# A gated edge network with segment sums: TensorE's loop over two chunks, two edge buffers, node features added into the sums, and a fold in column halves

## The edit

TensorE's loop body covers two chunks and runs twice as often; the last four chunks stay outside it. Two edge buffers take turns (two more serve only the first two chunks), so a chunk's load starts when the `first` of two chunks before is done. Node features come transposed, one block of 128 nodes per four chunks; GpSimd scales them by four and adds them to `sums` (the messages carry a factor of two), and VectorE's centring of them goes. The fold multiplies 64 columns of `sums` at a time by a 128x64 matrix into half of the partitions, over eight PSUM banks, inside the branch that skips the sweep. ScalarE squares from PSUM and copies every second group out of it; VectorE normalises the other groups straight from PSUM, and GpSimd those that were copied. The square-root function is called once ahead of the fold. At the start the order of loads, the clamping of the starts and the making of the bias rows differ.

```diff
-NODE_LOADS = 7
-SCALE = D // 2
+TURN = 2
+SLOTS = 2 * TURN
 ZEROS = SUM_COLS // 3, SUM_COLS * 2 // 3
...
+        fold_done, y_copied = sem("fold_done"), sem("y_copied")
+        squared, summed, std_ready, rstd_ready = sem("squared"), sem("summed"), sem("std_ready"), sem("rstd_ready")
+        normed, direct_normed = sem("normed"), sem("direct_normed")
         stored = sem("stored")
         def folded(f):
-            return p_second[f // 2 % 2][:, f % 2, :, :].rearrange("p t d -> p (t d)")
-        def sweep(eng, chunk_work, sems, before=None, after=None, settle=None):
+            banks = [p[:, o, :, :].rearrange("p t d -> p (t d)") for p in p_second for o in range(2)]
+            banks += [p[:, o, :] for p in p_first for o in range(2)]
+            return banks[f % 8][:, 0:FINAL * D]
...
+            def work():
                 if before:
                     before()
                 eng.wait_ge(chunk_outside_ready, 1)
@@ -170,11 +185,20 @@
                 if after:
                     after()
-        def norm(eng, f, normed):
+            if finish:
+                with eng.If(most < 1):
+                    finish()
+                with eng.Else():
+                    work()
+                    finish()
+            else:
...
-                sp.dma_start(x_in[s][:, :], x_edges[:, bass.ds(j * SLOTS + s, 1), :].rearrange("p a n -> p (a n)"))\
-                  .then_inc(x_loaded[s], 16)
...
+                slot = TURN + s if isinstance(j, int) and j == 0 and s < TURN else s % TURN
+                sp.dma_start(x_in[slot][:, :], x_edges[:, bass.ds(j * BODY + s, 1), :].rearrange("p a n -> p (a n)"))\
+                  .then_inc(x_loaded[slot], 16)
+            def load_dst_t(j):
+                part = bass.ds(j * BODY, BODY)
+                sp.dma_start(dst_t[:, part, :], dst_tiles[:, part, :]).then_inc(dst_t_in, 16)
+            def load_nodes(b):
+                sp.dma_start(x_t[:, :], x_nodes[:, bass.ds(b, 1), :].rearrange("d a n -> d (a n)")).then_inc(x_t_in, 16)
...
-            with sp.Fori(3, CHUNKS // SLOTS) as j:
-                for s in range(SLOTS):
-                    sp.wait_ge(first_done, j * SLOTS + (s + 1 - SLOTS))
+            for j in range(1, 3):
+                for s in range(BODY):
+                    sp.wait_ge(first_done, j * BODY + s + 1 - TURN)
                     load_x(j, s)
+                wait(sp, x_added, j - 1)
+                load_nodes(j - 1)
+                sp.wait_ge(rel_ready, j)
+                load_dst_t(j)
+            with sp.Fori(3, CHUNKS // BODY - 1) as j:
+                for s in range(BODY):
+                    sp.wait_ge(first_done, j * BODY + (s + 1 - TURN))
+                    load_x(j, s)
+                    if s == 1:
+                        sp.wait_ge(rel_ready, j)
+                        load_dst_t(j)
+                sp.wait_ge(x_added, j - 1)
...
+            pool.wait_ge(bias_two_in, 16)
+            pool.wait_ge(sums_zero, 1)
+            for h in range(2):
+                rows = slice(D * h, D * h + D)
+                pool.tensor_copy(bias_in[rows, :], bias_two[rows, h, :]).then_inc(bias_in_ready, 1)
+            pool.wait_ge(bias_in_ready, 2)
...
+            pool.wait_ge(starts_in, 16)
+            pool.tensor_scalar(starts[:, :, :], dst_starts[:, :, :], 0.0, float(LAST_BASE), ALU.max, ALU.min)\
+                .then_inc(starts_ready, 1)
...
+            def add_nodes(b):
+                pool.wait_ge(x_t_in, b * 16 + 16)
+                pool.tensor_tensor(x_t[:, :], x_t[:, :], fours[:, :].broadcast_to([D, P]), ALU.mult).then_inc(x_scaled, 1)
+                cols = bass.ds(b * P, P)
+                pool.wait_ge(x_scaled, b + 1)
+                pool.wait_ge(sums_added, b * (2 * BODY) + 4)
+                pool.tensor_tensor(sums[0:D, cols], sums[0:D, cols], x_t[:, :], ALU.add).then_inc(x_added, 1)
+            def add(b, s):
+                c = b * BODY + s
                 at = window_starts(c)
                 pool.wait_ge(sums_staged, c + 1)
                 for h in range(2):
+                    if s == 2 and h == 0:
+                        pool.wait_ge(x_added, b + 1)
                     wait(pool, sums_added, c * 2 + h)
                     pool.tensor_tensor(sums[:, bass.ds(at[h], WINDOW)], sums[:, bass.ds(at[h], WINDOW)],
                                        staged[s % 2][:, h, :], ALU.add).then_inc(sums_added, 1)
...
+                if s == 1:
+                    add_nodes(b)
...
+            pool.memset(fold[:, :], -1 / D).then_inc(consts, 1)
+            pool.wait_ge(consts, 1)
+            for h in range(2):
+                pool.affine_select(out=fold[:, :], in_=fold[:, :], compare_op=ALU.not_equal, fill=1 - 1 / D,
+                                   base=-D * h, pattern=[[-1, D]], channel_multiplier=1).then_inc(consts, 1)
+                pool.wait_ge(consts, 2 + h)
...
-            for h in range(2):
-                act.dma_start(bias_in[D * h:D * h + D, :], b_second[h:h + 1].rearrange("o n -> (o n)")
-                              .partition_broadcast(D)).then_inc(b2_in, 16)
...
+            act.activation(warm[:, :], warm_rows[0:1, 0:1], ACT.Sqrt)
+            act.wait_ge(eps_ready, 1)
             for f in range(FINALS + 1):
                 if f < FINALS:
-                    act.wait_ge(y_ready, f + 1)
+                    act.wait_ge(fold_done, f + 1)
                     if f >= 2:
                         act.wait_ge(summed, f - 1)
-                    act.activation(sq[f % 2][:, :, :], x_n[:, f * FINAL:(f + 1) * FINAL, :], ACT.Square)\
+                    act.activation(sq[f % 2][:, :, :].rearrange("p b d -> p (b d)"), folded(f), ACT.Square, scale=0.125)\
                        .then_inc(squared, 1)
+                    if not is_direct(f):
+                        act.activation(y[:, f * FINAL:(f + 1) * FINAL, :].rearrange("p b d -> p (b d)"), folded(f), ACT.Copy)\
+                           .then_inc(y_copied, 1)
                 if f:
                     cols = slice((f - 1) * FINAL, f * FINAL)
-                    act.wait_ge(var_ready, f)
-                    act.activation(stat[:, 2, cols], stat[:, 1, cols], ACT.Sqrt).then_inc(std_ready, 1)
+                    act.wait_ge(summed, f)
+                    act.activation(stat[:, 1, cols], stat[:, 0, cols], ACT.Sqrt, bias=eps[:, 0:1]).then_inc(std_ready, 1)
...
+                    dve.wait_ge(firsts_in, 32)
+                    bases(slice(0, BODY))
                     dve.wait_ge(bias_two_in, 16)
                     dve.wait_ge(second_warm, 1)
                     preset(biased)
-                    bases()
...
+                    dve.wait_ge(dst_t_in, j * 16 + 32)
                     if isinstance(j, int) and j == 0:
-                        dve.wait_ge(dst_t_in[1], 16)
+                        dve.wait_ge(base_ready, 2)
                     relative(j + 1)
...
+                if isinstance(j, int) and c == 1:
+                    bases(slice(BODY, CHUNKS))
...
-                if not isinstance(j, int) or j > 0:
-                    if s == 2:
-                        centre_sum(j)
-                    if s == 3:
-                        centre(j)
-                    if isinstance(j, int) and c == CHUNKS:
-                        centre_sum(j + 1)
-                    if isinstance(j, int) and c == CHUNKS + 1:
-                        centre(j + 1)
...
-            def residual(f):
-                cols = slice(f * FINAL, (f + 1) * FINAL)
-                dve.wait_ge(fold_done, f + 1)
-                if f == 0:
-                    dve.wait_ge(x_centred, BLOCKS)
-                x_f = x_n[:, cols, :].rearrange("p b d -> p (b d)")
-                dve.tensor_tensor(x_f, x_f, folded(f)[:, 0:FINAL * D], ALU.add).then_inc(y_ready, 1)
...
+                dve.reciprocal(stat[:, 2, cols], stat[:, 1, cols]).then_inc(rstd_ready, 1)
+                if is_direct(f):
+                    dve.wait_ge(rstd_ready, f + 1)
+                    norm(dve, f, folded(f).rearrange("p (b d) -> p b d", d=D), direct_normed)
+            for f in range(FINALS + 1):
                 if f < FINALS:
-                    residual(f)
-                if 0 < f <= FINALS:
-                    variance(f - 1)
-                if f > 1:
-                    inverse(f - 2)
-            norm(dve, FINALS - 1, last_normed)
+                    variance(f)
+                if f:
+                    inverse(f - 1)
...
-                    pe.wait_ge(x_loaded[c], 16)
-                    first(c, first_done)
+                    x = TURN + c if c < TURN else c % TURN
+                    pe.wait_ge(x_loaded[x], 16)
+                    first(c, x, first_done)
...
-            with pe.Fori(0, CHUNKS // BODY - 1) as j:
-                for s in range(BODY):
-                    c = j * BODY + s
+            with pe.Fori(0, (CHUNKS - BODY) // TURN) as j:
+                for s in range(TURN):
+                    c = j * TURN + s
                     sums_of(c, s)
```

(190 more changed lines are left out.)

28 lines of the change are left out of this document (11 added, 17 removed).

## What the kernel has to compute

```python
h = silu(e @ W1 + b1); h = silu(h @ W2 + b2)
g = silu(e @ G1 + g1); g = sigmoid(g @ G2 + g2)
summed = segment_sum(h * g, dst, 12500)
x = layernorm(x + (x + summed))          # 12500 x 64, fp32
```

## The kernel as it stood

| | |
|---|---|
| median of 3 runs | 997.38 us (994.78 to 999.64) |
| the profiled execution | 996.54 us, its span 995.0 us |
| mean granted TensorE clock | 0.993 |
| busy in the span: TensorE, weight loads | 973.7 us (98%), 754.2 us (76%) |
| busy: VectorE, ScalarE, GpSimd | 864.8 us (87%), 833.6 us (84%), 294.9 us (30%) |
| moved by DMA | 111.40 MB, 112 GB/s over the span |
| chain that ended last | PE 97%, DVE 1%, issue 1% |

### Profiler output for the unedited kernel

How to read it: one execution, slowest core, us unless ns; L and a number is a source line. 1 busy time by engine, 2 the same in 40 slices (tenths; PEclk the granted TensorE clock), 3 DMA queues, 4 the chain that set the end, 5 groups by cost and what they waited for, 6 DMA issues and landing times.

```text
span 995.0 us, 98251 instructions
## 1 busy us (share of the span) xinstructions
PE 973.7 (98%) x41763; PEld 754.2 (76%) x41765; DVE 864.8 (87%) x1928; ACT 833.6 (84%) x1208; POOL 294.9 (30%) x823
## 2 busy tenths in 40 slices
PE   7999999999999999999999999999999999999977
PEld 4677777777777777777777777777777777777767
DVE  6789888888988889889898898888888889888858
ACT  5788888888888888888888888888888888888844
POOL 5222232222322222222222222232222322322224
PEclk9999999999999999999999999999999999999989
DMA  6533343333333434433334343343333333333303
GB/s 218 185 111 110 106 114 106 109 113 105 112 110 107 114 106 108 113 106 114 106 107 114 106 111 110 106 114 107 109 112 105 112 109 108 114 105 110 112 2 130
DMA packets 60671, 111.40 MB, mean 112 GB/s; under 512 B 7281, under 2 KB 9457, under 8 KB 60530
## 3 DMA queue, kind: packets, MB, share of 16 engines
q1 hardware_dynamic: 59922, 111.02, 38.8%
q10 hardware_dynamic: 736, 0.20, 0.1%
HBM read 107.98 MB, written 3.21 MB: 112 GB/s over the span
## 4 chain that ended last, share of the span: by engine, by line
PE 97%; DVE 1%; issue 1%; DMA 0%; ACTq 0%; ACT 0%; DVEq 0%
PE p_second L595 37%; PE p_first L576 35%; PE p_first L607 18%; PE p_second L587 4%; PE p_second L688 2%; DMA bias_two<-b_second 0%; DVE base L453 0%; DVE p_second L374 0%; PE p_first L554 0%; ACTq L307 0%; DVE x_n L176 0%; DVE stat L530 0%; DVE msg L369 0%; DVE stat L532 0%; DVE x_n L525 0%
## 5 line engine op out<-in xcount | busy, mean ns | idle before, releaser
L281 POOL TENSOR_TENSOR sums<-sums,staged 128x48 f32 x784 | 271.7, 347 | 676.1 <-DVE staged L400 609.1
L595 PE MATMUL p_second<-w2g,hidden 64*64 64x64 f32 x25088 | 451.7, 219 | 5.6 <-issue 4.8
L595 PEld LDWEIGHTS p_second<-w2g,hidden 64*64 64x64 f32 x25088 | 439.8, 135 | 11.5 <-issue 4.9
L317 ACT ACTIVATE hidden<-p_first,b1g 128x1024 f32<-128x1024 f32 x392 | 438.8, 1119 | 3.4 <-PE p_first L576 3.3
L607 PEld LDWEIGHTS p_first<-onehot,msg 64*64 64x64 f32 x12544 | 268.8, 134 | 207.9 <-issue 192.7
L576 PE MATMUL p_first<-x_in,w1g 64*64 64x512 f32 x3136 | 424.1, 599 | 1.0 <-DMA x_in<-x_edges 0.9
L321 ACT ACTIVATE silu<-p_second 128x512 f32<-128x512 f32 x392 | 234.1, 597 | 128.2 <-PE p_second L595 103.2
L369 DVE SCALAR_TENSOR_TENSOR msg<-gate,silu 128x512 f32<-128x512 f32 x392 | 271.3, 692 | 71.4 <-ACT gate L322 64.6
L607 PE MATMUL p_first<-onehot,msg 64*64 64x48 f32 x12544 | 260.1, 217 | 2.4 <-DVE msg L369 2.1
L362 DVE TENSOR_TENSOR onehot<-iota,rel 128x384 f32<-128x384 f32 x392 | 234.2, 597 | 14.5 <-DVE rel L434 2.3
L374 DVE COPY p_second<-bias_two 128x1024 f32<-128x1024 f32 x196 | 238.6, 1217 | 2.5 <-DMA bias_two<-b_second 2.5
(11 more groups left out here) (48 smaller groups left out, 106.1 us busy)
## 6 DMA issues: line engine op xcount, KB each, us to landing
x_in<-x_edges SPq DMA_DIRECT2D x392, 256.0 KB, 2.7
x_n<-x_nodes SPq DMA_DIRECT2D x7, 448.0 KB, 4.7
out<-x_n SPq DMA_DIRECT2D x14, 224.0 KB, 1.9
dst_t<-dst_tiles SPq DMA_DIRECT2D x1, 1552.0 KB, 7.7
dst_first<-dst_firsts SPq DMA_DIRECT2D x2, 98.0 KB
w1g<-w_first ACTq DMA_DIRECT2D x1, 64.0 KB, 3.6
bias_two<-b_second ACTq DMA_DIRECT2D x1, 64.0 KB, 4.8
bias_in<-b_second ACTq DMA_DIRECT2D x2, 16.0 KB, 3.3
```

The lines of the kernel that those rows point to most:

```text
L281: pool.tensor_tensor(sums[:, bass.ds(at[h], WINDOW)], sums[:, bass.ds(at[h], WINDOW)], staged[s % 2][:, h, :], ALU.add).then_inc(sums_adde ...
L317: act.activation(hidden[s % 2][:, :, :], p_first[s % 2][:, :, :], ACT.Silu, bias=b1g1[:, 0:1])\
L595: last = pe.matmul(p_second[s % 2][D * h:D * h + D, o, t, :], hidden[s % 2][rows, h, edges], w2g2[rows, :], start=False, stop=True, skip_g ...
```

## A guess before measuring

TensorE was taken to bound the loop, its pace unchanged. Savings of about 6 us (fold), 2 (chain, function load), perhaps 1 (branch), 1.45 and about 1 (start) were summed to 10 to 12 us: 987 us, range 979 to 997.

## Timing with the edit

Change in run time: +1.1%.

The changed kernel takes 1,007.98 us (median; 1,007.67 to 1,009.92) against 997.3 us before: slower, a ratio of 1.0112 with a 95% interval of 1.0084 to 1.0139. The span grew from 995.0 to 1,005.8 us.

A forecast was written before the change was run, and what follows sets the result against it.

The forecast's parts named there:

- What VectorE loses in the loop and GpSimd gains is off the path.: In the loop: work moved from VectorE to GpSimd was claimed to cost no time; no size was given.
- So I expect the loop's pace to stay: In the loop: TensorE sets the pace, its matmuls there stay, so two chunks should still take 4.74 us.
- way to the slow side: Loop: edge load exceeds 3.7 us, or loop end costs 0.05 us a chunk, 19 us; about 1,006 us; slower chance 0.13.
- About 1 us is spare: Edge loads in the loop with two buffers: 3.7 us available, a load takes 2.7 us.
- The end: After the loop: faster fold saves about 6 us, shorter group chain and early function load 2, folding inside the branch maybe 1.
- The start: Ahead of and early in the loop: the 1.45 us wait goes, and reordered loads give about 1 us.
- the cold wait: TensorE's 1.45 us wait in the loop's cold third chunk, claimed to go with a body half as long.

## Looking back

### Why the prediction was wrong

**The main cause.** The change is slower because the node block reaches GpSimd too late. It is loaded behind the body's fourth edge load, which with two buffers is issued only two chunks ahead. GpSimd works in order and stops for the block (271.9 us in all), its next adds end late, VectorE's staging copy of the next chunk waits for them (41 us), and TensorE for the copy. A body of four chunks went from 9.585 to 9.842 us, 24.9 us over 97 bodies, and that outweighs the 13.4 us gained at the end. With the node load alone issued behind the first edge load of a body, the kernel took 982.1 us, 1.5% less than before the change; with loop and buffers of before but the node load as late as in the change, it took 1,013.0 us.

**The step that failed: "What VectorE loses in the loop and GpSimd gains is off the path."** No sum stands behind this step. What was at hand were busy shares, 30% for GpSimd, and a chain that was TensorE's to 97%; neither says when an engine's inputs come. VectorE may stage a chunk only when the adds of two chunks before are done, as there are two staging buffers, and in the change that closes a ring. From the start of the `first` that releases the node load to the block at GpSimd are 4.29 us (505.99 to 510.28); scaling and adding it holds GpSimd for 1.64 us (to 511.92); the two adds that the staging copy waits for end 0.90 us later (502.07 to 502.97, a body before); from there over the copy and the next chunk to that `first` again are 3.02 us (502.97 to 505.99). Together that is 9.85 us, only 0.26 us more than a body took before.

**"So I expect the loop's pace to stay": wrong, but not for the reasons weighed.** The prediction's way to the slow side was a late edge load or the loop's end, for about 1,006 us; the size came out (1,007.98 us), by luck, as the mechanism did not: no edge load came late, and the loop's end cost little. With the node load early, two buffers and two chunks gave 9.598 us a body, and four of each 9.578 us.

**"About 1 us is spare" for the edge loads: a little too much.** The fourth edge load of a body in the changed kernel, and how long it took to land:

```profile
L211 SPq DMA_DIRECT2D x_in<-x_edges x1: 333/333/333, 507.3 to 507.3; - x1
...
DMA to landing us min/median/max: 2.8/2.8/2.8
```

The block is there at about 510.1, and its `first` starts at 510.79: 0.7 us were spare, and the edge load did not bind. The sum left out that the load is issued 0.2 us after the `first` that releases it ends (507.06). With the node load put right ahead of this edge load, the edge block landed only 0.1 us before its `first`, which started 0.13 us later behind its `second`; that kernel took 993.18 us, not the 982.1 us of the early node load.

**The end: right in kind, too small.** 9 us were forecast for fold, chain and branch together, and 13.4 us came. From the fold's first matmul to the end it was 30.6 us before (964.36 to 995.0) and 21.1 us after (984.74 to 1,005.8): 9.6 us for a forecast of 8, with ScalarE at 0.95 us a group, not 1.1 to 1.2. The rest, 3.8 us, is the time from the last `first` to the fold, for which 1 us was forecast: the wait ahead of the warm-up fell from 4.38 to 1.03 us.

**The start: the cold wait went, the gain did not stay.** 2.5 us were forecast, and 0.7 us is what loop and end leave over. The wait in the loop's third chunk did go: before, TensorE's `second` stood idle four times with no releaser in the profile, 4.8 us in all, and after only once, for 1.57 us. Other waits, which the sum did not have, took the gain. The first `second` starts at 9.32 in both kernels, but now TensorE has stood idle for 2.27 us ahead of it, for GpSimd's bias rows, instead of 0.58. The granted clock from 9.3 to 12.5 us is then 0.50, the lower of its two levels (1.2 of 2.4 GHz), against 1.00 before; this `second` takes 1.99 us instead of 1.16 and the next `first` 1.80 instead of 1.07. Twice in the first bodies VectorE waits 2.0 us for target tiles, which now come one body at a time behind the body's other loads, and then TensorE waits 1.51 and 1.59 us for VectorE's staging copy. None of this was run alone.

Without the late load's 24.9 us the span would have been 24.9 - 10.8 = 14.1 us shorter than before; the kernel with the early node load was in fact 14.6 us faster (982.1 against 996.71 us on the same chip).

### What to carry to other kernels

An engine with much idle time is still on the path if it works in order and others wait for its results: for each new input, add up from the event that releases its load to the last result that needs it, and compare that with the event that next wants the result. Fewer buffers move not only their own loads but all that is queued behind them; a small load that is needed soon belongs well ahead of a large one that must wait, not right in front of one that is itself short of time (982.1 against 993.18 us here). A long wait in the table is not a cost by itself: with four buffers and the node load held back, 255 us of GpSimd's waiting for it cost the loop nothing, and in the changed kernel 272 us cost 25 us. Nor is the engine that a table names always the one waited for: check that the named instruction is one that the code waits for.

The Trainium skill's DMA: Bandwidth & Descriptors, section Rules for kernel authors, says to issue a DMA early and wait on its semaphore late, and that under 64 KB one pays mostly overhead. This case's traces agree with both: 32 KB took 2.1 us where 256 KB took 2.7 us, and the early issue gave back about 25 us.

### What the runs showed of the hardware that was not expected

A node block of 32 KB issued right behind an edge block of 256 KB landed after 2.4 us (median), and after 2.1 us with none ahead of it. Putting the fold inside the branch that skips the second sweep, instead of behind it, went with a wait ahead of the warm-up matmuls of 1.03 us in place of 4.38 us; that part was not run alone. After 2.27 us in which TensorE stood idle at the start of the changed kernel, its granted clock was 0.50 from 9.3 to 12.5 us, where it was 1.00 before the change after 0.58 us of idling, and the same 64 matmuls took 1.99 us instead of 1.16.
